# Attention block with a neighbour search: masked sums and the norms' last step leave VectorE, weighted values alternate between two PSUM banks, all engines get new instruction orders

**Profile.** The page is one execution under the profiler, slowest core; times in us unless marked ns, Lnnn a source line. Parts: engine busy times, 40 slices in busy tenths (PEclk is TensorE's granted clock), DMA queues, the critical chain, the costliest instruction groups (busy, mean ns, idle before and its releaser), DMA issues.

```text
span 6900.7 us, 208051 instructions
## 1 busy us (share of the span) xinstructions
PE 6210.9 (90%) x79430; PEld 4447.3 (64%) x79430; DVE 6038.0 (87%) x8509; ACT 4318.0 (63%) x10325; POOL 2825.4 (41%) x3399
## 2 busy tenths in 40 slices
PE   8999999989999999999999999999998585999999
PEld 4666666666666666666666666666666231888888
DVE  6999999999999999999999999999998467888887
ACT  4666666666666666666666666666666034777777
POOL 2444444444444444444444444444444200222222
PEclk9999999999999999999999999999999697999999
DMA  3222222222222222222222222222222402233232
GB/s 120 73 74 79 70 72 72 69 69 69 75 82 73 73 72 78 71 72 69 69 73 73 74 72 74 72 69 72 69 70 73 113 13 59 61 74 73 69 78 60
DMA packets 301376, 499.10 MB, mean 72 GB/s; under 512 B 103858, under 2 KB 217698, under 8 KB 299682
## 3 DMA queue, kind: packets, MB, share of 16 engines
q1 hardware_dynamic: 246733, 389.60, 18.9%
q10 hardware_dynamic: 53589, 95.21, 4.4%
HBM read 410.45 MB, written 74.30 MB: 70 GB/s over the span
## 4 chain that ended last, share of the span: by engine, by line
DVE 39%; PE 32%; issue 20%; DMA 5%; ACT 2%; DVEq 1%; SPq 0%; POOL 0%; ACTq 0%; POOLq 0%
DVE pd L1709 9%; DVE m L1699 9%; DVE idx L1705 8%; PE SCA L901 7%; PE PD L1138 6%; PE SCB L1124 4%; DVE mx L1721 4%; PE SCA L1124 4%; DMA gat<-low_scratch 3%; DVE gat L1653 3%; PE SCB L733 2%; PE PD L683 1%; PE SCA L1042 1%; PE SCB L1042 1%; PE TP L1050 1%
## 5 line engine op out<-in xcount | busy, mean ns | idle before, releaser
L1699 DVE MAX8 m<-pd 128x8 f32<-128x1024 f32 x1024 | 1244.6, 1221 | 158.3 <-issue 72.3
L1705 DVE FIND_INDEX8 idx<-m,pd 128x8 uint32<-128x1024 f32 x1024 | 1245.4, 1218 | 0.0
L529 POOL TENSOR_TENSOR prod<-prod,hm 128x480 f32<-128x480 f32 x384 | 396.1, 1031 | 1949.8 <-ACT prod L1326 1938.9
L1709 DVE MATCH_REPLACE8 pd<-m,pd 128x1024 f32<-128x1024 f32 x768 | 928.4, 1209 | 0.4
L1208 ACT ACTIVATE pd<-PD,xxcol 128x512 f32<-128x512 f32 x514 | 368.1, 716 | 732.7 <-PE PD L684 705.9
L708 PEld LDWEIGHTS MISC<-ptab,gat 128*128 128x128 bf16 x23400 | 643.0, 97 | 187.2 <-DVE gat L1653 98.7
L708 PE MATMUL MISC<-ptab,gat 128*128 128x24 bf16 x23400 | 653.7, 174 | 89.2 <-DVE gat L1653 89.2
L2023 DVE TENSOR_TENSOR gat<-maskT,con 120x2048 f32<-120x2048 f32 x256 | 582.4, 2305 | 118.6 <-PE SCB L1124 96.1
L1306 ACT ACTIVATE S<-SCA,mx 128x64 f32<-128x64 f32 (+1 forms) x2560 | 590.0, 405 | 116.6 <-DVE mx L1721 116.3
L1306 ACT ACTIVATE S<-SCB,mx 128x64 f32<-128x64 f32 (+1 forms) x2560 | 580.3, 387 | 19.4 <-DVE mx L1721 19.3
L683 PE MATMUL PD<-arena 128*128 128x512 f32 x1028 | 559.2, 626 | 33.0 <-ACT pd L1208 28.3
(11 more groups left out here) (272 smaller groups left out, 14335.6 us busy)
## 6 DMA issues: line engine op xcount, KB each, us to landing
gat<-low_scratch SPq DMA_DIRECT2D x396, 640.0 KB, 3.9
arena<-in_ctx ACTq DMA_DIRECT2D x33, 512.0 KB, 4.2
x_scratch<-arena ACTq DMA_DIRECT2D x33, 512.0 KB, 3.3
x3T_scratch<-reg ACTq DMA_DIRECT2D x33, 512.0 KB, 3.5
maskT<-in_mask SPq DMA_DIRECT2D x32, 512.0 KB
arena<-in_x ACTq DMA_DIRECT2D x32, 512.0 KB, 4.3
reg<-in_ctx ACTq DMA_DIRECT2D x32, 512.0 KB, 3.3
arena<-x3T_scratch SPq DMA_DIRECT2D x32, 512.0 KB, 6.7
```

The costliest lines, as they stand in the source:

```text
L1699: V.max(m, buf[:, :]).then_inc(found, 1)
L1705: last = V.max_index(idx[:, t, 8 * r:8 * r + 8], m, buf[:, :])
L1709: V.match_replace(buf[:, :], m, buf[:, :], -3.0e38).then_inc(found, 1)
```

**Old kernel.**

| what | value |
|---|---|
| time, median of 3 runs | 6917.75 us (6916.77 to 6922.37) |
| the profiled execution | 6902.51 us, span 6900.7 us |
| busy, share of the span | TensorE 90%, VectorE 87%, ScalarE 63%, GpSimd 41% |
| first and last start of the first masked sum (L1740, 32 times) | 136.1 and 5233.8 us, so 164.44 us a round |
| chain that ended last, by engine | VectorE 39%, TensorE 32%, issue 20%, DMA 5%, ScalarE 2% |

**Computes.**

```python
def chunk_layer(x, ctx, masks):                    # layers 0 and 2, q = k = v = ctx
    scores = einsum('bnqhd,bnkhd->bnhqk', qh, kh) * scale + where(km > 0, 0.0, NEG)
    out = einsum('bnhqk,bnkhd->bnqhd', softmax(scores), vh).reshape(N, T, C)
    out = (out @ W_out.T + b_out).transpose(0, 2, 1) * masks + x
    mu, var = mean(out, axis=2), mean(square(out - mu), axis=2)
    return (out - mu) * rsqrt(var + EPS)

def knn_layer(x_loc, x):                           # layer 3, x_loc = ctx
    pd = 2.0 * einsum('bdn,bdm->bnm', p, p) - xx[:, :, None] - xx[:, None, :]
    idx = top_k(pd, 30)[1]
    rel = pts[bidx, idx] - pts[:, :, None, :]      # then rho, theta, phi -> feat
    h = lrelu(bn(feat @ W1.T)); h = lrelu(bn(h @ W2.T)); h = lrelu(bn(h @ W3.T))
    return x + einsum('bnkc,bnk->bnc', x[idx], softmax(h[..., 0]))

x = chunk_layer(x, ctx, mask)                      # layer 0
x = x + lora_attention(x, ctx)                     # layer 1
x = knn_layer(ctx, chunk_layer(x, ctx, mask))      # layers 2 and 3
```

**Patch.** Each loop now has 16 turns of two rounds each. ScalarE empties the projections into SBUF with the bias (`project_evacuate`) and applies the norm as one scale and bias (`apply`); GpSimd multiplies by the mask and adds the residual (`blend`); VectorE keeps the moments, the reciprocal and a new product of 128x1 (`drop`). Weighted values and the transposes of outputs use bank n % 2 of TP by turns. Every engine's list in the round is written anew. Behind the loop, the first of four parts is loaded ahead of the last gather and the other two behind its broadcasts, the first layer's 12 chunks of the first part run between the steps of the gather, and the two `divide` steps come earlier. The diff, cut:

```diff
-DVE_STEPS = 18
+DVE_STEPS = 17
+AHEAD = 4
...
-        sm = sb("sm", [P, 16])
+        sm = [sb(f"sm{n}", [P, 16]) for n in range(2)]
...
+            with sp.Fori(0, NB // 2) as pair:
+                for u in range(2):
+                    rounds(pair * 2 + u)
+            sp.wait_ge(pair_ready, 4 * NB)
+            sp.wait_ge(sph_st, 16 * NB)
+            load_part(sp, 0)
+            sp.wait_ge(oproj_ready, 3 * NB)
+            sp.dma_start(MK, mlp_k).then_inc(mlp_ld, 16)
             spread(NB, NB - 1, NB - 3)
+            for q in range(1, PARTS - 1):
+                load_part(sp, q)
...
+                def blend(s, y):
+
+                    pool.wait_ge(proj_evac, i * 2 + s + 1)
+                    if s == 0:
+                        pool.wait_ge(x_ld, i * 16 + 16)
+                        pool.wait_ge(mask_ld, i * 48 + 48)
+                    settle(pool)
+                    G_.tensor_tensor(y[:, :], y[:, :], maskT[:, :], ALU.mult).then_inc(blend_step, 1)
+                    pool.wait_ge(blend_step, i * 2 + s + 1)
+                    settle(pool)
+                    G_.tensor_tensor(X1[:, :], X1[:, :], X0[:, :], ALU.add).then_inc((sum_done, res_done)[s], 1)
+
...
                 pool.wait_ge(split_ready, i + 1)
+                consume(i, 0)
+                consume(i, 1)
+                consume(i, 2)
                 sides(i, 0)
-                consume(i, 0)
                 sides(i, 1)
                 sides(i, 2)
-                consume(i, 1)
                 sides(i, 3)
-                tangents(i, 0)
-                consume(i, 2)
                 consume(i, 3)
+                blend(0, X1)
                 consume(i, 4)
                 consume(i, 5)
+                tangents(i, 0)
                 consume(i, 6)
                 consume(i, 7)
                 consume(i, 8)
+                blend(1, X0)
+                tangents(i, 1)
                 consume(i, 9)
-                tangents(i, 1)
                 consume(i, 10)
                 turn(i)
...
-                    elif bank == 0:
-                        pe.wait_ge(norm_done, i * 12 + n)
+                    elif bank == 0 and g > 1:
+                        pe.wait_ge(ot_evac, i * 12 + n - 1)
+                    base = g % 2 * 512
...
                 def outputs(n):
 
                     pe.wait_ge(norm_done, i * 12 + n + 1)
-                    if n % 4:
-                        pe.wait_ge(ot_evac, i * 12 + n)
                     for b in range(2):
-                        last = nc.tensor.transpose(TP[:, 512 + b * P:512 + (b + 1) * P],
-                                                   on[n % 2][:, b * P:(b + 1) * P], ident)
+                        o = n % 2 * 512 + b * P
+                        last = nc.tensor.transpose(TP[:, o:o + P], on[n % 2][:, b * P:(b + 1) * P], ident)
                     last.then_inc(ot_ready, 1)
...
+                chunk_values(0)
                 keys(0)
                 queries(0)
+                split(i)
                 distance(i, 1, 0, (pd_evac, i * 16 + 2))
-                split(i)
+                turn_context()
+                distance(i, 1, 1, (pd_evac, i * 16 + 3))
                 scores(0, 0)
-                chunk_values(0)
                 scores(0, 1)
-                distance(i, 1, 1, (pd_evac, i * 16 + 3))
+                fill(i, 0, MISC)
+                x3_half(i, 0, (pd_evac, i * 16 + 4))
                 turn_probs(0, 0)
-                fill(i, 0, MISC)
                 turn_probs(0, 1)
-                x3_half(i, 0, (pd_evac, i * 16 + 4))
-                turn_context()
+                fill(i, 1, MISC)
+                weigh(0, 0)
+                weigh(0, 1)
                 x3_half(i, 1, (tab_done, i * 2 + 1))
                 scores(0, 2)
-                weigh(0, 0)
+                turn_probs(0, 2)
+                fill(i, 2, MISC)
+                outputs(0)
+                turn_probs(0, 3)
                 distance(i, 2, 0, (tab_done, i * 2 + 2))
-                fill(i, 1, MISC)
-                weigh(0, 1)
...
+            pe.wait_ge(coef_done, 1)
+            pe.wait_ge(part_ld[0], 16)
+            for n in range(PCH):
+                if n >= AHEAD:
+                    fill(NB, n - AHEAD, (MISC, PD)[(n - AHEAD) % 2], 1)
+                pe.wait_ge(l1_seen, n + 1)
+                first_layer(n, n % 2)
+            for n in range(PCH - AHEAD, GROUPS):
+                fill(NB, n, (MISC, PD)[n % 2], 1)
...
+                def apply(n, y):
+
+                    act.wait_ge(scale_done, i * 2 + n + 1)
+                    A(y[:, :], y[:, :], ACT.Identity, bias=drop[:, :], scale=rstd[:, :]).then_inc(xl_done, 1)
+
+                def project_evacuate(s, y):
+
+                    act.wait_ge(oproj_ready, i * 3 + s + 1)
+                    A(y[:, :], TP[:, :], ACT.Identity, bias=bof[:, s:s + 1]).then_inc(proj_evac, 1)
...
-                    got = TP[:, 0:rows * (width + 1)].rearrange("p (r d) -> p r d", d=width + 1)
-                    step(V.reciprocal(sm[:, 0:rows], got[:, :, width]))
+                    got = TP[:, n % 2 * 512:n % 2 * 512 + rows * (width + 1)].rearrange("p (r d) -> p r d", d=width + 1)
+                    step(V.reciprocal(sm[n % 2][:, 0:rows], got[:, :, width]))
                     V.tensor_tensor(on[n % 2][:, :].rearrange("p (r d) -> p r d", d=width), got[:, :, 0:width],
-                                    sm[:, 0:rows].unsqueeze(2).broadcast_to([P, rows, width]), ALU.mult)\
+                                    sm[n % 2][:, 0:rows].unsqueeze(2).broadcast_to([P, rows, width]), ALU.mult)\
                         .then_inc(norm_done, 1)
...
-                def masked(s, y):
-
-                    dve.wait_ge(oproj_ready, i * 3 + s + 1)
-                    V.scalar_tensor_tensor(y[:, :], TP[:, :], bof[:, s:s + 1], maskT[:, :], ALU.add, ALU.mult)\
-                        .then_inc(oproj_used, 1)
-
-                def residual(s):
-
-                    dve.wait_ge(oproj_used, i * 3 + s + 2)
-                    if s == 0:
-                        dve.wait_ge(x_ld, i * 16 + 16)
-                        step(V.tensor_tensor(X1[:, :], X1[:, :], X0[:, :], ALU.add))
-                        settle(dve)
-                    else:
-                        V.tensor_tensor(X1[:, :], X1[:, :], X0[:, :], ALU.add).then_inc(res_done, 1)
 
...
+                    if y is X1:
+                        dve.wait_ge(sum_done, i + 1)
...
-                def scaled(n, y):
+                def scaled(n):
 
                     dve.wait_ge(std_done, i * 2 + n + 1)
                     step(V.reciprocal(rstd[:, :], std[:, :]))
-                    V.tensor_scalar(y[:, :], y[:, :], mv[:, 0:1], rstd[:, 0:1], ALU.subtract, ALU.mult)\
-                        .then_inc(xl_done, 1)
-
...
                 normalise(3)
-                search(2, 7, 11)
-                masked(0, X1)
-                residual(0)
+                search(2, 4, 6)
+                onehot(i, 6)
+                search(2, 6, 11)
                 moments(X1)
+                search(3, 0, 1)
+                scaled(0)
+                search(3, 1, 4)
                 front(1, 0)
-                scaled(0, X1)
-                search(3, 0, 1)
-                onehot(i, 5)
-                search(3, 1, 6)
-                onehot(i, 6)
+                search(3, 4, 7)
                 front(1, 1)
-                search(3, 6, 10)
                 divide(i)
+                search(3, 7, 8)
+                onehot(i, 7)
+                onehot(i, 8)
...
+            for n in range(AHEAD):
+                stats(n, n % 2)
...
+                if n == 6:
+                    divide(NB)
+                if n + AHEAD < PCH:
+                    stats(n + AHEAD, n % 2)
+            for q in range(1, PARTS):
+                first_stats(q * PCH // 2, (q + 1) * PCH // 2)
+                if q == 1:
+                    divide(NB + 1)
```

More of the change, by code:

```diff
@@ L199, in program @@
         pick_step = sem("pick_step")
+        proj_evac, sum_done, blend_step = (sem(n) for n in ("proj_evac", "sum_done", "blend_step"))
+        scale_done = sem("scale_done")
         search_step = [sem(f"search_step{n}") for n in range(2)]
@@ L210, in program @@
             "rel_step", "side_step", "turn_step", "div_in", "div_done"))
+        part_ld = [sem(f"part_ld{q}") for q in range(PARTS)]
         mlp_ld, stat_in, stat_ps, tstd_done, coef_done, h3_st, att_ld, att_lin, att_in, att_exp = (sem(n) for n in (
@@ L329, in spread, with rounds @@
                                  .partition_broadcast(P)).then_inc(oh_ld[n % NOH], 16)
-            with sp.Fori(0, NB) as i:
+            def rounds(i):
                 mrow = mask_in[i, :, :]
@@ L539, in _, with rounds @@
             relative(0)
-            steps = [0]
-            with pool.Fori(0, NB) as i:
+            def rounds(i):
+                steps = [0]
                 def step(ins):
@@ L607, in _ @@
                 assert steps[0] == 9
```

(294 more changed lines are left out.)

143 lines of the change are left out of this document (42 added, 101 removed).

**After the run.** The edit saved 5.3% of the run time.

The changed kernel takes 6553.15 us (median of 4 runs, 6539.84 to 6560.36) against 6920.06 us before (4 runs): a ratio of 0.9466, 95% interval 0.9446 to 0.9485, or 367 us less. The profiled execution took 6548.45 us, with a span of 6546.7 us.

A forecast was written before the change was run, and what follows sets the result against it. In the rounds TensorE and VectorE were taken to bind almost together, with TensorE longest after the change. From 6917.75 us, 186 for the loop and 75 for the tail gave 6657, rounded to 6655 us; 8 in 10 between 6565 and 6770.

The forecast's parts named there:

- The stretch behind the loop: Last gather and first layer after the 32 rounds: 75 us less, from fewer early loads, interleaved work and earlier divides.
- Both terms: Behind the loop: 40 us counted for the gather's broadcast wait and 35 us for the rest.
- VectorE's passes removed: In each round: masked sums, residual additions and scalings leave VectorE, two tiny products come; 6.4 us less, leaving about 145.5 us.
- TensorE keeps its 150.6 us and becomes the longest: In each round: TensorE's busy time stays and exceeds VectorE's, so the round falls 5.8 us to about 158.6 us.
- Fewer turns of the loop I leave out of the sum: Loop turns: the saving from fewer turns was given no term in the forecast time.
- its forecast of 186 us: The loop: the round's expected fall of 5.8 us, taken over 32 rounds.
- The other side: In-order ScalarE and GpSimd path bare some 10 us a round: loop loses 115 us, about 6960 us; slower 0.07.

The follow-up runs named there:

- the change without pairs: The changed kernel with one edit undone, 32 loop turns of one round instead of 16 of two: 6644.47 us, ratio 0.9611 to the kernel before.

**Why the time fell by more than forecast.**

The main cause of the 367 us is the work taken off VectorE, which pays only with the new instruction orders and the second PSUM bank. The main cause of the 102 us beyond the forecast is the halved number of loop turns. In the changed kernel, six VectorE passes of 6.2 us a round put back cost 240 us (6793.24 against 6553.15). The same passes moved away in the old orders, on one bank, made the kernel 244 us slower (7162.74 against 6918.65). So neither part gives the gain alone. The loop's turns add 91 us (6644.47 us with one round a turn), and the stretch behind the loop 70.5 us. The parts sum to about 400 us, more than the whole, so they overlap.

- *The stretch behind the loop, forecast to fall by 75 us: right in size.* From the last residual addition to the first batch norm it was 223.7 us and is 153.2 us, 70.5 us less: 34.9 us up to the gather's last matmul (forecast 40) and 35.6 us behind it (forecast 35). Both terms stood without a working, so how well each fits may be luck. The 38.79 us broadcast of the last gather is gone. The forecast read it as a wait of that length, which it was not: other steps of the gather ran meanwhile, and TensorE's longest wait there was 15.6 us. The loads were to hide behind other work, and do so in part: TensorE waits 6.4 us for the last part's load of 17.06 us and 13.6 us for another part's, where it waited 29.1 us before.
- *VectorE's passes removed, 6.4 us a round: right.* The moved passes stand on ScalarE (1.1 to 1.2 us each) and GpSimd (2.37 us each), and VectorE's busy time fell from 151.5 to 145.2 us a round.
- *"TensorE keeps its 150.6 us and becomes the longest", so that the round falls by 5.8 us: wrong in the first half.* It is the longest, by 1 us, but with the same matmuls its busy time fell from 150.8 to 146.1 us a round. The eight key matmuls of a round went from a mean of 833 to 657 ns, the eight query matmuls from 710 to 605 ns, the 32 of the last projection from 639 to 601 ns; on average over 24 whole rounds these took 25.5 us of busy time a round and take 22.2. The 128 value matmuls, half of which now open the round, rose from 4.3 to 4.9 us. So the 150.6 us was no fixed work: with the time of VectorE's six passes put back it rose to 152.3 us, at a mean granted clock of 0.92 against 0.97. With one round a turn the changed kernel's round in the profiled execution already fell by 6.9 us, to 157.64, and not by the 5.8 forecast, 35 us over 32 rounds. That execution was the fastest of its four, so by the medians this miss is smaller.
- *"Fewer turns of the loop I leave out of the sum": the step that failed, and the larger miss.* The forecast gave no reason for putting this at nothing. At a turn of the kernel before, TensorE stood 2.7 us and came back at a clock of 0.50. With one round a turn the changed kernel takes 91 us more (6644.47 us); in the profiled executions it is 74 us. By the medians, then, the changed kernel with one round a turn lies 11 us below the forecast of 6655 us, which left the turns out. In the profiled executions the 74 us and the 35 us above cover the 107 us by which the loop beat its forecast of 186 us (9.15 us in 32 rounds, 293 us). The profile before had the wait in sight: of the 158.3 us that VectorE idled ahead of the search's first pass, 72.3 us are put down to "issue", time in which the engine waited for nothing that the profile shows. How much of a turn's price reaches the time differs between the kernels: the same edit in the old kernel saved only 29 us (6887.4 us).
- *The other side, some 10 us a round of bare path over ScalarE and GpSimd, forecast at 6960 us: it exists in the old orders, and costs more.* There VectorE waits 5.0 us a round for GpSimd's sum and TensorE 4.0 us for keys from ScalarE, and the kernel takes 7162.74 us. The stretch behind the loop is the old one there; without its 75 us this side of the forecast would stand at 7033 us. With the new orders VectorE waits 0.2 us a round, as the sum is asked for behind search steps that need nothing from it.

What stays open is the worth of the new orders apart from the second bank: with one bank the new orders take 7190.36 us, since they count on two, and two banks in the old orders were not run. Open too is how much of the 240 us comes by the clock, and why a turn costs less in the old order.

**What to carry to other kernels.**

Taking work off a busy engine paid here only where the in-order lists had independent work between the moved step and the one that needs it; price the move by the gap it opens in the list, not by the time it takes off. Price a loop's turn on every engine, with the slow matmuls behind it, and give it a term of its own: the same edit was worth 29 us in one order and 91 us in another. When a forecast rests on an engine's busy time as a floor, look at the mean of one instruction at different places first: a floor that includes low-clock stretches can move, here from 150.8 to 146.1 us a round, and to 152.3 us with VectorE's time put back.

**What the hardware showed beyond expectation.**

- TensorE behind a loop turn: 2.3 to 2.9 us of wait, and in the kernel before some 6 us at a granted clock of 0.50. In the changed kernel the matmuls behind 12 of 13 turns were slow as well (64 of them took 2.64 to 3.69 us in place of 2.08); behind the thirteenth, after 2.65 us of wait, they ran at full clock. What sets the two apart stays open.
- In two kernels the time went with the granted clock from run to run: before, 6900.52 us at 0.946 and 6931.57 us at 0.939; the change without pairs, 6622.06 us at 0.959 and 6663.76 us at 0.949. That is 42 to 44 us for each 0.01. It does not hold for every kernel: the changed one took 6548.45 us at 0.965 and 6539.84 us at 0.961. Which of the two drives the other was not tested.
- Added VectorE time came back with interest: 6.2 us a round of it cost 7.9 us, while the clock went from 0.97 to 0.92.
